# Graph layer on one core: one window of nodes per chunk of edges, counted from the chunk's first node and moved into two blocks of sums by shifted identities

## The diff under test

The one-hot of a chunk is counted from the chunk's first node instead of from a block's first node, so one group of 15 products sums up to 128 nodes wherever they lie. ScalarE copies these sums out of PSUM, with a slice of a wide identity that is shifted by the first node's place in its block; TensorE multiplies them by the two halves of the slice (`move`, during the next chunk's products), and VectorE adds the results to the two blocks. Chunks of more than 128 nodes get further windows (`add_extras`, `extra_windows`). The slot is released after the 15 products. The shifts, blocks and counts of windows are worked out in setup from two new arrays (`chunk_ends`); some memsets move behind the feature stage.

```diff
-            dve.tensor_copy(dst_f[:], dst)
+            dve.tensor_tensor(dst_f[:].rearrange("p (t c) -> p t c", c=CHUNK_COLS), dst.rearrange("p (t c) -> p t c", c=CHUNK_COLS),
+                              ends[:, 0].unsqueeze(2).to_broadcast([P, CHUNKS, CHUNK_COLS]), ALU.subtract)
             dve.tensor_tensor(prev_mask[:], dst, before, ALU.is_equal)
             then(dve.tensor_tensor(next_mask[:], dst, after, ALU.is_equal))
...
-            then(dve.memset(last_block[:], 0))
-            then(dve.tensor_single_scalar(last_block[:, 2:CHUNKS + 2], cols(dst)[:, :, CHUNK_COLS - 1],
-                                          P.bit_length() - 1, ALU.arith_shift_right))
+            span_i = view(work, 0, [P, CHUNKS], i32)
+            span = view(work, CHUNKS, [P, CHUNKS])
+            span_ones = view(work, 2 * CHUNKS, [P, CHUNKS])
+            spans = view(work, 3 * CHUNKS, [P, CHUNKS])
+            then(dve.memset(windows[:], 0))
+            dve.memset(span_ones, 1.0)
+            dve.memset(windows[:, SHIFT_OF, 0:1], P)
+            dve.tensor_single_scalar(windows[:, BLOCK_OF, 1:], ends[:, 0], P.bit_length() - 1, ALU.arith_shift_right)
+            dve.tensor_single_scalar(windows[:, SHIFT_OF, 1:], ends[:, 0], P - 1, ALU.bitwise_and)
+            then(dve.tensor_tensor(span_i, ends[:, 1], ends[:, 0], ALU.subtract))
+            dve.tensor_scalar(is_first[:], windows[:, SHIFT_OF, 1:], node_id[:, 0:1], None, ALU.is_equal)
+            dve.tensor_scalar(windows[:, SHIFT_OF, 1:], windows[:, SHIFT_OF, 1:], -1.0, float(P), ALU.mult, ALU.add)
+            then(dve.tensor_single_scalar(span_i, span_i, P.bit_length() - 1, ALU.arith_shift_right))
+            dve.tensor_copy(windows[:, EXTRAS_OF, 1:], span_i)
+            then(dve.tensor_copy(span, span_i))
+            then(dve.tensor_tensor_scan(out=spans, data0=span_ones, data1=span, initial=0.0, op0=ALU.mult, op1=ALU.add))
+            then(dve.tensor_copy(windows[:, EXTRAS_TO, 1:], spans))
...
-                        sp.wait_ge(chunk_free, t + 1)
+                        sp.wait_ge(sums_psum, t + 1)
...
-                pool.sem_inc(chunk_free, SLOTS)
+                pool.sem_inc(sums_psum, SLOTS)
                 for t in range(CHUNKS):
                     u = t % SLOTS
                     real = min(P, -(-(EDGES - t * CHUNK_EDGES) // CHUNK_COLS))
-                    pool.wait_ge(chunk_free, t + 1)
+                    pool.wait_ge(sums_psum, t + 1)
...
-
-                    for j in range(0 if u == 0 else 2, 3):
-                        first_of[u + j] = dve.value_load(last_block[P - 1:P, ds(t + j, 1)], min_val=0, max_val=NODE_TILES - 1)
-                    return first_of[u], first_of[u + 1], first_of[u + 2]
-
-                def one_hot(z, t, b, u, signal=onehot_ready):
+                def of_window(which, n, most):
+                    return dve.value_load(windows[0:1, which, ds(n, 1)], min_val=0, max_val=most)
+
+                def one_hot(z, t, w, u, signal=onehot_ready):
 
                     iota = psum[:, SUMS + u, IOTA_AT:IOTA_AT + P]
                     dve.scalar_tensor_tensor(onehot[:, z], iota.unsqueeze(1).to_broadcast([P, CHUNK_COLS, P]),
-                                             block_base[:, ds(b, 1)],
+                                             block_base[:, ds(w, 1)],
                                              dst_f[:, ds(t * CHUNK_COLS, CHUNK_COLS)].unsqueeze(2).to_broadcast([P, CHUNK_COLS, P]),
                                              ALU.add, ALU.is_equal).then_inc(signal, 1)
 
                 def block_sums(b):
                     return acc[:, ds(b, 1)].rearrange("p o h c -> p (o h) c")
 
-                def get_factor(t):
-
-
-                    dve.wait_ge(first_step, 2 * t + 1)
+                def get_factor(t, u):
+
                     dve.wait_ge(decay_psum, t + 1)
-                    dve.tensor_scalar(factor[:], psum[:, SMALL, 16:16 + HEADS], 1.0, None, ALU.add).then_inc(first_step, 1)
-
-                def add_first(t, u, b):
-
-                    dve.wait_ge(sums_psum, t + b + 1)
-
-                    dve.wait_ge(first_step, 2 * t + 2)
-                    dve.wait_ge(extra_added, b + 1)
-                    sums = block_sums(b)
+                    dve.tensor_scalar(factor[:, u], psum[:, SMALL, 16:16 + HEADS], is_first[:, ds(t, 1)], 1.0, ALU.mult, ALU.add).then_inc(factor_ready, 1)
+
+                def add_window(t, u):
+
+                    b = of_window(BLOCK_OF, t + 1, NODE_TILES - 1)
+                    dve.wait_ge(moved_psum, t + 2)
+                    dve.wait_ge(factor_ready, t + 2)
+                    low = block_sums(b)
                     for h in range(HEADS):
-                        last = dve.scalar_tensor_tensor(sums[:, h, :], sums[:, h, :], factor[:, h:h + 1],
+                        last = dve.scalar_tensor_tensor(low[:, h, :], low[:, h, :], factor[:, u, h:h + 1],
                                                         psum[:, SUMS + u, h * HEAD_COLS:(h + 1) * HEAD_COLS], ALU.mult, ALU.add)
-                    last.then_inc(first_step, 1)
-
-                def add_last(t, first, last):
-
-                    with dve.If(first < last):
-                        dve.wait_ge(sums_psum, t + last + 1)
-                        dve.tensor_tensor(block_sums(last), block_sums(last),
-                                          psum[:, MORE, 0:ROW].rearrange("p (h c) -> p h c", h=HEADS), ALU.add).then_inc(extra_added, 1)
+                    last.then_inc(low_added, 1)
+                    dve.wait_ge(low_added, t + 2)
+                    high = block_sums(b + 1)
+                    dve.tensor_tensor(high, high, psum[:, MORE, 0:ROW].rearrange("p (h c) -> p h c", h=HEADS), ALU.add).then_inc(moved_added, 1)
+                    dve.wait_ge(moved_added, t + 3)
+
+                def add_extras(t, u):
+
+                    n = of_window(EXTRAS_OF, t + 1, NODE_TILES - 1)
+                    with dve.If(n > 0):
+                        before = of_window(EXTRAS_TO, t, NODE_TILES)
+                        b = of_window(BLOCK_OF, t + 1, NODE_TILES - 1)
+                        off = of_window(SHIFT_OF, t + 1, P)
+                        dve.tensor_copy(extra_shift, wide[:, ds(off, 2 * P)])
+                        with dve.Fori(1, n + 1) as w:
+                            x = before + w
+                            at = nc.s_assert_within(b + w, 1, NODE_TILES - 1, skip_runtime_bounds_check_because="a window starts at or below its last edge's node")
+                            one_hot((u + 1) % SLOTS, t, w, (u + 1) % SLOTS, extra_ready)
+                            dve.wait_ge(extra_psum, x)
+                            dve.tensor_copy(extra_sums, psum[:, MORE, 0:ROW]).then_inc(extra_copied, 1)
+                            for j in range(2):
+                                dve.wait_ge(extra_moved[j], x)
+                                sums = block_sums(at + j)
+                                dve.tensor_tensor(sums, sums, psum[:, MORE, 0:ROW].rearrange("p (h c) -> p h c", h=HEADS),
+                                                  ALU.add).then_inc(extra_added[j], 1)
+                                dve.wait_ge(extra_added[j], x)
 
                 def kv_variance(k, z):
 
...
                 numerators(0, 0)
 
                 def body(t, i, u, phase, more):
-                    before, first, last = blocks(t, u)
                     k = i * 2 + u - 1
+                    add_extras(t, u)
                     if more:
-                        one_hot((u + 1) % SLOTS, t + 1, last, (u + 1) % SLOTS)
+                        one_hot((u + 1) % SLOTS, t + 1, 0, (u + 1) % SLOTS)
                         front(t + 1, i + (u + 1) // SLOTS, (u + 1) % SLOTS)
-                    add_last(t - 1, before, first)
-                    with dve.If(first < last):
-
-                        one_hot(SLOTS, t, first + 1, (u + 1) % SLOTS, extra_ready)
-                    with dve.If(first + 1 < last):
-                        if more:
-                            across(t + 1, (u + 1) % SLOTS)
-                        with dve.Fori(first + 2, last + 1) as b:
-
-                            dve.wait_ge(sums_psum, t + b)
-                            dve.tensor_tensor(block_sums(b - 1), block_sums(b - 1),
-                                              psum[:, MORE, 0:ROW].rearrange("p (h c) -> p h c", h=HEADS), ALU.add).then_inc(extra_added, 1)
-                            one_hot(SLOTS, t, b, (u + 1) % SLOTS, extra_ready)
-                    if more:
-                        with dve.If(last < first + 2):
-                            across(t + 1, (u + 1) % SLOTS)
+                        across(t + 1, (u + 1) % SLOTS)
                     if phase == "kv" and u:
                         kv_variance(k, u - 1)
                     if more:
-                        numerators(t + 1, (u + 1) % SLOTS, lambda: get_factor(t))
+                        numerators(t + 1, (u + 1) % SLOTS, lambda: get_factor(t, u))
```

(157 more changed lines are left out.)

9 lines of the change are left out of this document (1 added, 8 removed).

## The program it belongs to

```python
dst = jnp.minimum((3750 * jax.random.uniform(..., (120000,)) ** 2.0).astype(jnp.int32), 29999)
...
feat_all = jnp.einsum('ni,rhid->rnhd', inputs, conv_weights)     # 8 relations, 4 heads, 64 columns
feat_src_e = feat_all[edge_type, edge_src]
el = jnp.sum(feat_src_e * attn_l[edge_type], axis=-1)
er = jnp.sum(feat_dst_e * attn_r[edge_type], axis=-1)
e = jax.nn.leaky_relu(el + er, negative_slope=LEAKY_SLOPE)
m = jax.ops.segment_max(e, edge_dst, num_segments=N_NODES)
ex = jnp.exp(e - m[edge_dst])
denom = jax.ops.segment_sum(ex, edge_dst, num_segments=N_NODES)
alpha = ex / denom[edge_dst]
h = jax.ops.segment_sum(alpha[..., None] * feat_src_e, edge_dst, num_segments=N_NODES)
...
x = x + gnn(xn, ...) + mix(xn, ...)     # mix: linear attention over all nodes, 8 heads
x = x + ffn(layernorm(x), ...)          # on the 1,874 nodes of largest weight
```

## The kernel as it stood

| what | value |
|---|---|
| time, median of 3 runs | 1781.28 us (1780.06 to 1782.15) |
| profiled execution: its time, and the span of its trace | 1779.48 us, 1777.3 us |
| busy: TensorE products, VectorE, GpSimd, ScalarE | 1452.8, 1193.2, 1035.7, 468.8 us |
| gathers (GpSimd, line 725) | 945, of 952 ns each, 899.4 us in all; first starts at 279.21 us, last at 1519.01 us |
| one-hots (VectorE, line 835) | 92, of 2213 ns each |
| columns of rows scaled (VectorE, line 821) | 63, of 4194 ns each |
| block sums added: first block (line 858), second (line 866) | 267 ns for each of 4 heads; 425 ns |

### Its profile

The page is one execution under the profiler, slowest core; times in us unless marked ns, Lnnn a source line. Parts: engine busy times, 40 slices in busy tenths (PEclk is TensorE's granted clock), DMA queues, the critical chain, the costliest instruction groups (busy, mean ns, idle before and its releaser), DMA issues. The chain is left out here.

```text
span 1777.3 us, 23129 instructions
## 1 busy us (share of the span) xinstructions
PE 1452.8 (82%) x6270; PEld 1055.1 (59%) x6271; DVE 1193.2 (67%) x2628; ACT 468.8 (26%) x1137; POOL 1035.7 (58%) x1085
## 2 busy tenths in 40 slices
PE   6999991586788787988998999988898999914897
PEld 4888881354455564656665666666666666613675
DVE  7556999777666676668676777767665665587311
ACT  2753440233222332223222332221111111021321
POOL 2534005577777777777777777775776667101651
PEclk9999996699898898889999999999999999956999
DMA  9975666334343344333443334332333333010320
GB/s 353 419 257 221 255 251 212 83 107 110 107 108 105 106 108 108 104 104 106 108 108 106 106 106 108 108 106 76 106 103 95 94 95 94 14 54 1 88 70 17
DMA packets 81727, 221.68 MB, mean 125 GB/s; under 512 B 34021, under 2 KB 41337, under 8 KB 75921
## 3 DMA queue, kind: packets, MB, share of 16 engines
q0 software_dynamic: 50240, 134.39, 27.4%
q1 hardware_dynamic: 26834, 52.70, 8.6%
q10 hardware_dynamic: 4608, 34.08, 4.7%
HBM read 164.97 MB, written 56.14 MB: 124 GB/s over the span
## 5 line engine op out<-in xcount | busy, mean ns | idle before, releaser
L725 POOL DMA_INDIRECT rows_mem<-features,feat_idx x945 | 899.4, 952 | 461.7 <-issue 281.8
L1084 PE MATMUL psum<-rows_mem,work 128*128 128x260 f32 x2760 | 737.2, 409 | 84.3 <-DVE rows_mem L821 45.9
L1084 PEld LDWEIGHTS psum<-rows_mem,work 128*128 128x128 f32 x2760 | 519.6, 199 | 223.1 <-DVE rows_mem L821 67.8
L821 DVE TENSOR_TENSOR rows_mem<-rows_mem,psum 128x3900 f32<-128x3900 f32 x63 | 264.2, 4194 | 0.0
L590 PE MATMUL psum<-rows_mem 128*128 128x260 f32 x960 | 224.3, 390 | 5.2 <-ACT rows_mem L492 4.7
L835 DVE SCALAR_TENSOR_TENSOR work<-psum,block_base,dst_f 128x1920 f32<-128x1920 f32 x92 | 203.6, 2213 | 36.9 <-issue 36.6
L590 PEld LDWEIGHTS psum<-rows_mem 128*128 128x128 f32 x960 | 181.9, 194 | 32.2 <-ACT rows_mem L492 5.2
L1132 PE MATMUL psum<-work,misc 128*128 128x512 f32 x240 | 122.5, 636 | 4.5 <-PE psum L1084 0.3
L980 ACT COPY pass_t<-psum 4x256 f32<-4x256 f32 x63 | 22.7, 361 | 300.9 <-PE psum L1049 300.9
L357 DVE TENSOR_TENSOR_SCAN work<-psum,carry,work 128x105 f32<-128x105 f32 x288 | 95.1, 412 | 4.3 <-DMA work<-heads_of_runs 4.0
L801 DVE TENSOR_TENSOR reach_f<-first_run,psum 128x60 f32<-128x60 f32 (+1 forms) x63 | 13.7, 217 | 125.5 <-PE psum L1065 125.4
(11 more groups left out here) (259 smaller groups left out, 1744.9 us busy)
## 6 DMA issues: line engine op xcount, KB each, us to landing
features<-rows_mem ACTq DMA_DIRECT2D x30, 1040.0 KB, 5.1
heads_of_runs<-work SPq DMA_DIRECT2D x1, 15120.0 KB, 73.2
work<-heads_of_runs SPq DMA_DIRECT2D x9, 1680.0 KB, 8.4
rows_mem<-features,feat_idx POOLq DMA_INDIRECT x945, 2.8
x_res<-in_x SPq DMA_DIRECT2D x1, 3072.0 KB, 13.5
out<-x_res SPq DMA_DIRECT2D x2, 1280.0 KB
acc<-in_edges SPq DMA_DIRECT2D x1, 2362.5 KB, 51.0
rows_mem<-in_conv ACTq DMA_DIRECT2D x2, 1040.0 KB, 8.0
```

The lines of the kernel that those rows point to most:

```text
L725: pool.indirect_dma_start(out=rows[0:real, u, c], out_offset=None, in_=features, in_offset=bass.IndirectOffsetOnAxis(ap=feat_idx[0:real, n ...
L821: dve.tensor_tensor(row4, row4, hc(ex).rearrange("p h c -> p c h").unsqueeze(3).to_broadcast([P, CHUNK_COLS, HEADS, HEAD_COLS]), ALU.mult) ...
L1084: last = nc.tensor.matmul(psum[:, bank, 0:ROW], onehot[:, z, c], rows[:, u, c], start=(c == 0), stop=(c == CHUNK_COLS - 1))
```

## A guess before measuring

The prediction took GpSimd's gathers, 952 ns each, to set the main stage's pace, although TensorE has more busy time. It summed 1781 - 37 (slot waits) - 8 (end) + 4 (setup) = 1740 us, range 1725 to 1758.

## Measured

The edit hardly moved the run time (+0.35%).

| | time, us | ratio to before (95% interval) |
|---|---|---|
| before | 1781.72 (median of 8 runs) | |
| with the change | 1788.47 (median of 8 runs) | 1.0035 (1.0024 to 1.0046) |

The change made the kernel slower by 0.35%, where 2.3% faster was forecast. The work did go away: the page of the changed kernel has 63 one-hots in place of 92 (line 867) and 1890 records of products in place of 2760 (line 1118).

The account below looks back on a forecast made before the run.

Parts of the forecast that it names:

- The gathers set the pace at 18.8 us a chunk, and only waits for slots can be won.: Main stage: 63 chunks of 15 gathers take 1185 of 1240 us; only 59.5 us is waiting for TensorE to release slots.
- the break between the phases: Main stage, between the keys' and the queries' phase: some 8 us of GpSimd's slot waits should stay.
- Of the 59.5 us of waits, 37 go.: Main stage: 13.6 us before the fourth chunk stays; of the other 46, late releases go, about 37 us gained.
- 8 us less at the end.: After the last gather: two serial second groups, about 7.2 us each, go; copy, move and adds cost 4; net about 8.
- 4 us more in setup.: Setup: about ten small VectorE operations are added, an estimated 4 us.
- The way to a slower time: a longer chain of copies, moves and adds.: Main stage: landing-to-release chain outgrows its slack, each chunk a microsecond over its gathers, about 1800 us; chance of slower 0.05.

## Review

### Why the prediction was wrong

**The main cause.** 1740 us were forecast. With the change the kernel took 1788 us, and not the 1746 us that it takes without the stall told here, because VectorE stood 6.7 us at the end of every pass of its first main loop, while instructions were loaded again. The trace shows 72 packets of code more (100 against 28), four of them, 33 KB, in 10 us around one stall. From 400 to 1130 us there are 65, against 4 in the kernel before and 5 with the loop moved as told next. In the built program the loop had grown from 257 to 265 instructions. With 30 idle instructions put ahead in setup, which move the loop in the program and change nothing in it, the stall was gone and the kernel took 1746.3 us; with one of the three pieces of code for further windows, which never run, taken out of the loop, 1745.8 us. In the kernel before, 280 instructions in that loop that are never run made a stall of up to 8.4 us and cost 26 us.

The Trainium skill, Runtime: NRT & Kernel Launch, section Instruction fetch mechanics, says that an engine's code comes in blocks of 16 KiB, of which two are held for most engines, and that a taken branch out of them waits for a DMA. Four packets of 8.2 KB come to two such blocks, which agrees; but a pass has about five, and no run here shows which code they hold.

**How 6.7 us became 3.3.** A pass of three chunks has 56.5 us of gathers. GpSimd stood 2.2 to 4.1 us for each stall (46.1 us in 14 passes). Most of the rest was time that VectorE had to spare. With the loop moved by the 30 idle instructions, it waits for gathered rows, between 400 and 1130 us (total us, times, longest):

```profile
DVE lin L815 <- DMA rows_mem<-features,feat_idx: 33.4, 25, 2.7
```

That is some 2.6 us a pass, and in the changed kernel, with the stall, there is no such wait.

TensorE is not shown to have added to the loss. Behind a stall VectorE does wait 5.2 us for TensorE's carries, against 1.2 to 2.7 in the other chunks, and TensorE's granted clock is low. Here are windows of the changed kernel, a quiet stretch and then the stall and what follows (the columns: the stretch and its length, busy us and count of TensorE, its weight loads, VectorE, ScalarE and GpSimd, then the granted clock, the DMA share and GB/s):

```profile
655.00:675.00 20.00, 16.29 (x69) 10.40 (x68) 16.04 (x33) 7.99 (x21) 15.12 (x17) 1.00 0.42 108
692.00:698.00 6.00, 6.00 (x14) 3.35 (x13) 0.00 (x0) 0.73 (x2) 4.55 (x5) 0.53 0.41 103
698.00:709.00 11.00, 7.90 (x25) 4.99 (x24) 4.28 (x10) 0.88 (x2) 8.25 (x10) 0.69 0.39 106
709.00:718.00 9.00, 7.44 (x37) 5.08 (x36) 7.95 (x18) 2.68 (x10) 4.04 (x5) 1.00 0.26 67
```

0.53 is about the lower of the clock's two levels. But this fall is no work of the stall. TensorE had stood 1.66 and then 2.38 us for VectorE just before the products of 692 us. With the loop moved and no stall, it stands 1.67 and 2.38 us at the same place of a pass, and its clock is at the lower level there too:

```profile
732.00:734.00 2.00, 2.00 (x6) 1.70 (x7) 1.84 (x5) 0.71 (x2) 1.39 (x3) 0.50 0.35 104
```

A second low stretch, 702 to 708 us, comes after TensorE has stood 3.1 us for VectorE behind the stall, and at that place there is none with the loop moved. Yet what VectorE waits for TensorE in all is as long per chunk without the stall as with it. Between 400 and 1130 us the changed kernel has 134.2 us in 37 chunks, 3.6 us each:

```profile
DVE reach_f L838 <- PE psum L1102: 108.4, 37, 5.3
DVE work L829 <- PE psum L1095: 25.8, 37, 0.9
```

With the loop moved it is 142.4 us in 39 chunks, 3.7 us each:

```profile
DVE reach_f L840 <- PE psum L1104: 88.4, 39, 3.5
DVE work L831 <- PE psum L1097: 54.0, 38, 3.8
```

**Step by step.**

- *The gathers set the pace at 18.8 us a chunk, and only waits for slots can be won.* Right. With the stall gone, GpSimd waits for slots only before the fourth chunk (15.1 us) and at the break between the phases (11.3 us).
- *Of the 59.5 us of waits, 37 go.* This step failed. It counted the code for further windows at nothing, since it should not run, and so took a chunk without a second group of products to be ready within its gathers. That code made VectorE's loop longer, and the waits rose to 73.8 us, 46.1 of them from the stall. With the loop moved they were 26.4 us, so 33 us would have gone; the break kept 11 us and not 8. Of the 33 us 5 come back, because a gather that need not wait still has its 0.3 us before it (286.9 us of such idle time in place of 281.8). The stretch from the first to the last gather fell by 28 us, from 1239.8 to 1211.5.
- *8 us less at the end.* Right: from the last gather to the tail's first reciprocal the changed kernel took 31.8 us against 40.4, 8.6 us less.
- *4 us more in setup.* Right: the first gather came 4.1 us later.
- *The way to a slower time: a longer chain of copies, moves and adds.* The sign came true, by another cause. With the loop moved, the copies, moves and adds were all still there at 1746 us.

The sum of 1740 us is within 0.4% of the 1746 us that the changed kernel took with its loop moved. What it left out was the code itself: that instructions which never run take up room in a loop.

**What stays open.** Which places are bad ones. The kernel before with 20 instructions that are never run, a loop of 279, took 1783.5 us, and 22 instructions further on 1783.8 us; neither stalled, and the loop of 265 in the changed kernel did. By the built program's count of instructions a stall was expected in the second of the two, and none came; so how a bad place can be told beforehand is open. Nor is it shown why another 6 us go when all the code for further windows is taken out (1740.1 us); 3.7 of them are gathers that take 947 ns in place of 951.

### What to carry to other kernels

When a hardware loop grows, count its instructions, those under conditions that never hold too, and look at the idle time before the first instruction of a pass: a long "issue" there, with more packets on the queue of instructions, was code being loaded here, and it went when the code's place or length alone was changed. Take rare code out of the loop, or move the loop by some idle instructions and measure again; here 30 of them were worth 42 us. And before a change is given up as slower, see whether its loss comes once in a pass, or in every chunk.

### What the runs showed of the hardware that was not expected

- Before the first one-hot of a pass VectorE stood 0.2 us with the changed kernel's loop moved and hardly any code loaded (5 packets from 400 to 1130 us; at most 1.5 us in the kernel before, with 4), 6.7 us where code was loaded (65 packets), and 8.2 to 8.4 us in the loop with 280 instructions that are never run.
- Length alone does not decide: 279 instructions cost at most 1.7 and 2.1 us at two places, 265 at a bad place 6.7 us.
- A low clock beside a stall need not be its work: TensorE's granted clock was 0.50 at the same place of a pass with the stall (692 to 696 us) and without it (732 to 734 us, the loop moved). Both times TensorE had stood 1.7 and 2.4 us for VectorE just before.
